# Value products over 36 columns and scores in two pairs of row tiles, in the first attention of an eight-stage network

## The edit

A value product now streams 36 columns of the values, laid flat, in place of 9. It begins at the same column of `ps_o`; the first 9 columns are its own head, and the 27 behind them are overwritten by the products of the next heads (or, behind the last head, are not read). The value tile gets a ninth block of 72 columns, which is filled with zeros (and ones, as in the other blocks), so that the last product of the last sequence reads inside it. The scores of a unit are made in two calls, each for two row tiles: two float32 score products, then their two mask products. Each call waits only for its own half of `e`, and the second call stands behind the second turn of the unit before.

```diff
--- before.py
+++ after.py
@@ -952,6 +952,7 @@
     HALF = B // 2
 
     def pool_part(pool):
+        nc.gpsimd.memset(g.v1[:, B, :, 0:8], 0.0)
         nc.gpsimd.memset(g.v1[:, :, :, 8:9], 1.0).then_inc(ones_set, 1)
         pool.wait_ge(g.rows_in, 16 * 6)
         for b in range(B):
@@ -999,7 +1000,7 @@
 
 def grouped_attention(nc, g, a, w):
 
-    U, KB, SCALE = 2 * B, 3, 8 ** -0.5
+    U, KB, SCALE, WIDE = 2 * B, 3, 8 ** -0.5, 36
     HALF = B // 2
     with Stage(nc, "att1") as st:
         means_ready, rstd_ready = st.sem("means"), st.sem("rstd")
@@ -1059,26 +1060,26 @@
                     mm.then_inc(q_made, 1)
                 pe.wait_ge(w.wo.landed, 16)
 
-                def scores(q):
+                def scores(q, n):
                     b, c = q // 2, q % 2
+                    pair = (2 * n, 2 * n + 1)
                     pe.wait_ge(kbd_ready, q + 1)
                     if q == 0:
                         pe.wait_ge(qT_ready, 4)
                         pe.wait_ge(mask_ready, 1)
                     else:
-                        pe.wait_ge(e_ready, 2 * q)
+                        pe.wait_ge(e_ready, 2 * q - 1 + n)
                     if c == 0 and b:
                         pe.wait_ge(mask_ready, b + 1)
-                    for i in range(4):
+                    for i in pair:
                         rows = slice(32 * i, 32 * i + 32)
                         nc.tensor.matmul(ps_s[:, i, :], qT[rows, c, b, :],
                                          kbd[rows, q % KB, :, :].rearrange("p r t -> p (r t)"), start=True, stop=False)
-                    for i in range(4):
+                    for i in pair:
                         mm = nc.tensor.matmul(ps_s[:, i, :].rearrange("p (r t) -> p r t", r=4), g.ident16[:, :],
                                               maskneg[:, b, :].unsqueeze(1).to_broadcast([P, 4, P]),
                                               start=False, stop=True)
-                        if i % 2:
-                            mm.then_inc(s_ready, 1)
+                    mm.then_inc(s_ready, 1)
 
                 def turn(q, i):
                     t = 4 * q + i
@@ -1096,8 +1097,9 @@
                         pe.wait_ge(o_ready, b)
                     for r in range(4):
                         h = (q % 2) * 16 + 4 * i + r
-                        mm = nc.tensor.matmul(ps_o[:, h * 9:(h + 1) * 9], pt[:, t % 2, r * P:(r + 1) * P],
-                                              g.v1[:, b, h // 4, :], start=True, stop=True)
+                        at = (b * 8 + h // 4) * 9
+                        mm = nc.tensor.matmul(ps_o[:, h * 9:h * 9 + WIDE], pt[:, t % 2, r * P:(r + 1) * P],
+                                              g.v1_flat[:, at:at + WIDE], start=True, stop=True)
                     mm.then_inc(pv_done, 1)
 
                 def turn_o(b):
@@ -1115,13 +1117,16 @@
                                               start=(c == DC - 1), stop=(c == 0))
                     mm.then_inc(y_ready, 1)
 
-                scores(0)
+                scores(0, 0)
+                scores(0, 1)
                 for q in range(U):
                     b, c = q // 2, q % 2
                     turn(q, 0)
                     if q + 1 < U:
-                        scores(q + 1)
+                        scores(q + 1, 0)
                     turn(q, 1)
+                    if q + 1 < U:
+                        scores(q + 1, 1)
                     values(q, 0)
                     if c == 0 and b:
                         turn_o(b - 1)
@@ -2728,7 +2733,8 @@
                 w[n].source = a.by_name[f"{layer}_ffn_w{n + 1}T"].rearrange("(c p) f -> p c f", p=P)
         conv_with_loads(nc, g, a)
         until_att1 = ctx.enter_context(ExitStack())
-        g.kT1, g.v1 = scoped(until_att1)("kT1", [P, DC, B, P]), scoped(until_att1)("v1", [P, B, 8, 9])
+        g.kT1, g.v1_flat = scoped(until_att1)("kT1", [P, DC, B, P]), scoped(until_att1)("v1", [P, (B + 1) * 72])
+        g.v1 = g.v1_flat[:, :].rearrange("p (b h w) -> p b h w", h=8, w=9)
         ternary_ffn(nc, g, a, "ffn0", g.w0)
         grouped_attention(nc, g, a, g.wa1)
         until_att1.close()
```

## The program it belongs to

```python
def _L1_xattn_ref(X, encoder_output, causal_mask, padding_mask, Wq, bq, Wk, bk, Wv, bv, Wo, bo):
    HID, H, G = (256, 32, 8)
    HD = HID // H           # 8
    HPG = H // G            # 4
    b = X.shape[0]          # 8; LQ = LKV = 128
    q = X @ Wq.T + bq
    k = encoder_output @ Wk.T + bk
    v = encoder_output @ Wv.T + bv
    q = q.reshape(b, LQ, G, HPG, HD).transpose(0, 2, 3, 1, 4)
    k = k.reshape(b, LKV, G, HD).transpose(0, 2, 1, 3)
    v = v.reshape(b, LKV, G, HD).transpose(0, 2, 1, 3)
    scores = jnp.einsum('bgrqd,bgkd->bgrqk', q, k) / jnp.sqrt(jnp.float32(HD))
    scores = jnp.where(causal_mask[None, None, None, :, :], -jnp.inf, scores)
    scores = jnp.where(padding_mask[:, None, None, None, :], -jnp.inf, scores)
    w = jax.nn.softmax(scores, axis=-1)
    out = jnp.einsum('bgrqk,bgkd->bgrqd', w, v)
    out = out.reshape(b, H, LQ, HD).transpose(0, 2, 1, 3).reshape(b, LQ, HID)
    return out @ Wo.T + bo

# in reference():
x = x + _L0_ffn_ref(_layernorm(x, axis=-1), L0_ffn_w1, L0_ffn_w2)
x = x + _L1_xattn_ref(_layernorm(x, axis=-1), ctx_2048, ...)
x = x + _L1_ffn_ref(_layernorm(x, axis=-1), ...)
```

## Baseline

| | |
|---|---|
| time, median of 3 runs | 1130.29 us (1118.64 to 1132.12) |
| the profiled execution: its time | 1127.44 us |
| the profiled execution: its span | 1125.6 us |
| mean granted TensorE clock over the span | 0.782 |
| busy over the span: TensorE / its weight loads | 768.8 us (68%) / 511.0 us (45%) |
| busy over the span: VectorE, ScalarE, GpSimd | 531.8, 307.7, 303.2 us |
| first attention: from about 168 to 340 us of the span | 172 us |

### One profiled run, no edit

How to read it: one execution, slowest core, us unless ns; L and a number is a source line. 1 busy time by engine, 2 the same in 40 slices (tenths; PEclk the granted TensorE clock), 3 DMA queues, 4 the chain that set the end, 5 groups by cost and what they waited for, 6 DMA issues and landing times. The chain is left out here.

```text
span 1125.6 us, 12382 instructions
## 1 busy us (share of the span) xinstructions
PE 768.8 (68%) x4267; PEld 511.0 (45%) x4268; DVE 531.8 (47%) x1056; ACT 307.7 (27%) x492; POOL 303.2 (27%) x319
## 2 busy tenths in 40 slices
PE   4966559999997354989698999992697620287000
PEld 2423326776774123788546555551453410276000
DVE  4976935655545875788241111116245540022332
ACT  2013524443434342455131222220264200011000
POOL 3941021101006453344045000005000057300771
PEclk9988977877778675599599999995599655599555
DMA  9800000000000000000492111112001411195353
GB/s 328 309 17 1 1 0 1 1 1 1 1 1 1 0 1 20 1 2 1 164 382 71 38 47 37 42 33 75 1 2 54 130 62 39 50 286 177 96 99 67
DMA packets 55607, 74.16 MB, mean 66 GB/s; under 512 B 7500, under 2 KB 46487, under 8 KB 55554
## 3 DMA queue, kind: packets, MB, share of 16 engines
q1 hardware_dynamic: 44866, 55.60, 14.9%
q0 software_dynamic: 6144, 13.54, 4.9%
q10 hardware_dynamic: 4544, 4.33, 1.3%
HBM read 54.80 MB, written 21.89 MB: 68 GB/s over the span
## 5 line engine op out<-in xcount | busy, mean ns | idle before, releaser
L2052 PE MATMUL moe_ps_gu<-arena,moe_rowsT 128*128 x184 | 85.0, 605 | 5.9 <-issue 5.1
L1099 PEld LDWEIGHTS att_ps_o<-v,att_pt 128*128 128x128 f32 x512 | 71.1, 215 | 9.0 <-ACT att_pt L1163 8.3
L1099 PE MATMUL att_ps_o<-v,att_pt 128*128 128x9 f32 x512 | 70.6, 268 | 5.4 <-ACT att_pt L1163 5.3
L2153 DVE TENSOR_TENSOR moe_h<-moe_silu,moe_ps_gu 128x512 f32<-128x512 f32 x23 | 15.8, 688 | 113.7 <-ACT moe_silu L2119 113.7
L2273 POOL DMA_INDIRECT moe_gate_up<-moe_y_slots,moe_slot x48 | 46.2, 962 | 86.0 <-DMA moe_y_slots<-moe_y 71.7
L1208 DVE TENSOR_REDUCE att_top<-att_ps_s 128x8 f32<-128x1024 f32 x32 | 39.0, 1219 | 57.4 <-PE att_ps_s L1077 57.4
L2264 POOL DMA_INDIRECT moe_z_slots<-moe_Z,moe_slot x48 | 46.9, 976 | 54.5 <-DVE moe_slot L1755 40.2
L1163 ACT COPY att_pt<-att_ps_t 128x512 f32<-128x512 f32 x64 | 36.5, 585 | 83.2 <-PE att_ps_t L1089 83.1
L1976 POOL DMA_INDIRECT moe_Z<-moe_y_slots,moe_slot x16 | 15.3, 957 | 154.5 <-DMA moe_y_slots<-moe_y 147.5
L2052 PEld LDWEIGHTS moe_ps_gu<-arena,moe_rowsT 128*128 128x128 f32 x184 | 33.1, 189 | 44.2 <-issue 44.2
L1037 POOL TENSOR_TENSOR att_kbd<-kT,head_of_four 128x512 f32<-128x512 f32 x16 | 16.6, 1044 | 127.7 <-PE att_ps_s L1077 127.7
(11 more groups left out here) (387 smaller groups left out, 1749.4 us busy)
## 6 DMA issues: line engine op xcount, KB each, us to landing
arena<-in_L_gate_up_dram SPq DMA_DIRECT2D x8, 1024.0 KB, 14.7
moe_gate_up<-in_L_gate_up_dram SPq DMA_DIRECT2D x16, 512.0 KB, 5.9
moe_z_slots<-zeros SPq DMA_DIRECT2D x11, 512.0 KB, 8.2
arena<-in_L_down_dram SPq DMA_DIRECT2D x8, 512.0 KB, 12.7
moe_down<-in_L_down_dram SPq DMA_DIRECT2D x8, 512.0 KB, 8.5
moe_rows<-moe_z_slots SPq DMA_DIRECT2D x8, 384.0 KB, 7.4
moe_y_slots<-moe_y ACTq DMA_DIRECT2D x8, 384.0 KB, 6.2
moe_rows<-moe_z_slots SPq DMA_DIRECT2D x23, 128.0 KB, 2.0
```

What stands on the lines that cost most here:

```text
L1099: mm = nc.tensor.matmul(ps_o[:, h * 9:(h + 1) * 9], pt[:, t % 2, r * P:(r + 1) * P], g.v1[:, b, h // 4, :], start=True, stop=True)
L2052: mm = nc.tensor.matmul(ps_gu[:, k, which, :], rowsT[:, k, c, :], gate_up_at(e, c, which), start=(c == 0), stop=(c == DC - 1))
```

## On the chip

Change in run time: +9.0%.

The changed kernel takes 1229.11 us (median of 4 runs, 1223.16 to 1233.88) against 1131.2 us before: the ratio is 1.0903, with a 95% interval of 1.0787 to 1.102. It is slower by about 9%, where no change beyond 2% was forecast.

What follows compares the result with a forecast made beforehand. TensorE was taken to bound the first attention: 1130 - 26 (half-clock time saved) + 18 (split) = 1122 us, stated as 1121 us since the next stage may begin with the higher clock; range 1102 to 1143 us.

Steps and rivals of the forecast that it cites:

- Which engine bounds the stage: In the first attention, TensorE was taken as the bound, busy for 163.36 of 172 us.
- A wider value product costs nothing by itself: Value products of the first attention: weight loads set the pace, so 36 columns fit under them at no cost.
- Three quarters of the half-clock time will vanish, 26 us: First attention: wider value products remove about three quarters of 79 us at half clock; 59 us become 33, saving 26.
- The split costs 18 us: Score products, two row tiles at a time: 1.1 us more for each of 16 units, 18 us at full clock.
- Its way to the slower side, 1155 us: First attention: clock still falls as before, split costs 25 us, giving 1155 us; chance of slower by over 2% 0.08.
- VectorE gets its first pair no earlier, and freeing a pair sooner removes little: First attention: VectorE still waits for the same products; TensorE's own wait for VectorE before scores is only 0.7 us.

## Looking back

### Why the prediction was wrong

**The measured outcome and its cause.** The kernel became 9% slower because the score products now run on two row tiles at a time. This costs twice. First, a pair takes as long as four side by side: at the lower clock 2.01 us from its start to its mask products, where all four took 2.03. Two pairs make 4.02 us, 2.0 us more in each of 16 units, 32 us. Second, and larger, the block of four row tiles and four mask products was the stretch in which the clock rose again after it had fallen. Without it TensorE stays at 1.2 GHz from about 172 us to the stage's end, and the turns, value products and output products, which the split does not touch, run at that clock: of the stage's 94 us some 62 are left for this, an estimate by subtraction. With the split alone the kernel took 1221.49 us; with the split and value products over 128 columns it took 1106.35 us, with the clock at 1.00 in the middle of the stage. The traces of the kernels with 36 and with 128 columns, the same order of work, have the stage's last output product at 434.9 and at 317.0 us: that puts about 118 us on the clock, part of the pairs' price at it included. Which property of the four row tiles side by side lifts the clock, no run here separates; the runs show that putting them back beside the 36 columns lifts it (0.85 in the stage, 1114.29 us), and that 128 columns do so too.

**Which engine bounds the stage: right.** TensorE did, and does so more: busy for 263.27 of 266 us.

**A wider value product costs nothing by itself: right.** Eight instructions of value products (a float32 product is two) took 0.96 us at 9 columns, 0.98 at 36 and 1.05 at 128, all at full clock, and their eight weight loads 0.97 us at 9 columns and at 128.

**Three quarters of the half-clock time will vanish, 26 us: wrong in size, and wrong as a step of this change.** With 36 columns alone the stage's clock rose from 0.77 to 0.85 and 16 us were gained (1130.66 to 1114.29 us). The time at half clock, read from the means, went from 79 us (a mean of 0.77 over 172 us) to about 46 us (0.86 over the 163 us of the shorter stage), so some two fifths of it vanished and not three quarters. The price of it was near: 33 us of half clock gave back 16, where 59 were to give 26. With the split beside them 36 columns gained nothing: 1229.11 us against 1221.49 with 9.

**The split costs 18 us: this is the step that failed.** It was priced by the time of its instructions at full clock, 1.1 us a unit, and its effect on the clock was left out. The trace of before held the warning: each of the thirteen times that the clock came back in the stage, it did so between 0.9 us before and 1.6 us behind the end of the block of four score products and four mask products, the very block that the split takes apart. The prediction looked only at where the clock fell, behind the nine-column products, and not at what lifted it. Its way to the slower side, 1155 us, had the clock fall "as before", so it too took for granted that it would come back as before. The price of the instructions themselves was right at the higher clock: the second pair adds 1.05 us a unit there. At the lower clock, where the changed kernel runs, it adds 2.0. A whole unit at the higher clock took 8.56 us with the split and 8.19 without, only 0.37 more, since 0.70 us of waiting for ScalarE's copies had stood in the latter; the widths differ there, 128 and 36 columns.

**VectorE gets its first pair no earlier, and freeing a pair sooner removes little: right.** At the lower clock VectorE's first maximum begins 3.10 us after the first score product in the kernel before (213.47 and 210.37 us) and 3.08 us after it in the changed one (188.12 and 185.04 us). TensorE's only wait for VectorE ahead of score products, 0.7 us once in the stage, is gone from the changed kernel, and it could give back no more than that. Another wait of TensorE, for ScalarE's copies (0.70 us in the unit that was compared), is in the kernel with 36 columns alone and not in the one with the split and 128 columns; split and width differ together there, so which of them removed it stays open.

**What did not explain it.** The turn between the pairs: with the pairs back to back the kernel took 1231.67 us. Mask products in two groups: with four score products together and the mask products on either side of the turn it took 1113.79 us, the same as with the scores whole.

The Trainium skill (TensorE: Matmul & The Clock Gate, Part 3) says that small products in distinct row groups run at the same time, and its table under "Why this matters for your kernels" that a K=32 product alone takes as long as a K=128 one, the gain being tile concurrency. The traces agree on the concurrency: 2.08 us for two row tiles, 2.09 for four. Part 1 of that page of the Trainium skill has the clock depend on how busy the engine has been, and as a rule of thumb warns of idle gaps. Here the measurement decides: in the changed kernel TensorE's rows have no idle time in 200 us, and the clock stays at 0.50 for all of them. Rows that count an engine as busy do not tell how much of the array is at work.

### What to carry to other kernels

When TensorE moves between its two clocks, find both stretches in the trace: the one after which the clock falls, and the one in which it rises again. A change that thins out the second can cost more than its own instructions, even where the engine never stands idle. Where weight loads set the pace (eight of them 0.97 us, the eight instructions that use them 0.96), more columns in each product are nearly free and can lift the clock: 128 of them, of which 9 are kept, turned a loss of 8 to 9% into a gain of 2.4% (2.0 to 2.9%).

### What the runs showed of the hardware that was not expected

- The lower clock can last with TensorE busy all the time: 200.00 of 200 us busy, PEclk 0.50.
- With the score products in pairs, 9 and 36 columns gave the same clock, 0.51, with nothing gained from the wider ones; 128 columns gave 1.00 from 180 to 316 us. No width between was run.
- Two row tiles of score products take as long as four side by side, at either clock: 2.01 and 2.03 us to the mask products at 1.2 GHz, 1.06 and 1.07 at 2.4 GHz.
- Eight instructions of float32 value products over 128 columns take 1.05 us at full clock, 0.07 us more than eight over 36.
